# Audio tower kernel: input frames loaded first, weight preparation placed behind stages of the first pair of clips, first scores ahead of the second pair's frames

## The chip, the core and the metric

The kernel runs on one core of one Trainium2 chip. The core has five engines that run side by side, each with a queue of its own: TensorE (PE, matrix products), VectorE (DVE), ScalarE (ACT), GpSimd (POOL) and SyncE (SP, which here issues all DMA transfers). The metric is the device time of one execution in microseconds (us). Of the kernel before there are three timed runs with a median of 2086.43 us, and one further execution that the hardware profiler recorded.

## The reference, cut to what matters

```python
h = cos_transform(frames(x))                  # 32 clips, 313 frames of 128 samples each
h = h + attention(layernorm(h))               # scores, softmax, sum over the 313 frames of a clip
h = h + ffn(layernorm(h), ...)                # experts chosen by keys, below

q = (hs @ Wq.T + bq).reshape(b, s, 8, 64)     # 8 heads
q = (q - mean) / sqrt(var + 1e-5) * ln_g + ln_b
s0 = l2norm(q[..., :32]) @ l2norm(keys0).T    # 64 keys in each half
s1 = l2norm(q[..., 32:]) @ l2norm(keys1).T
# the 16 best of each half, the 16 best of their sums, softmax over them,
# then gelu(hs . down[e]) * weight, summed over up[e]
```

So there are weights that depend on no input clip: `Wq` with its mean over each head taken out, products of `Wq` and the keys, sums with `ln_g`, `ln_b` and `bq`. The kernel prepares them once.

## The kernel before, in words

The 32 clips are worked on in 16 pairs. A pair has 626 rows (frames), which are cut into 5 tiles of 128 rows. Each engine has its program written out by hand, in the order that the function `drive` gives; all engines walk the same order, and semaphores alone tie them together. There is no planner.

`drive` knows three kinds of pieces, each with a place `(t, p)`, `t` from -1 to 4 and `p` from 0 to 3:

- `front(j, t, p)`: the stages of pair `j` before its tiles. `(-1,3)`: transpose the frames (`xT`), the cosine product (`hc`), sums of squares (`ss1`). `(0,1)` to `(0,3)`: reciprocal roots by three Newton steps on POOL (`newton1`), scaled rows `xns`, their transpose `xnT`, and the attention products `S0`; `(1,0)`: `S1`. ACT takes their exponentials `E`. `(1,1)`: the products `O` of `E` and `xns`; `(1,3)`: DVE makes `h2c` from them. `(2,0)`: ACT takes the squares of `h2c` (`ss2`) and writes `h2n`; then POOL's `newton2`, ACT's `hid`, and at `(2,2)` PE's transposes `hT` and the products `P0`; `(3,0)`: `P1`. ACT squares them (`sq`). `(3,2)`: the variance products `VAR`. `(3,3)`: DVE and POOL turn them into standard deviations. `(4,0)`: PE transposes these (`ST0`, `ST1`), ACT copies them (`stdT`).
- `slot(k, t, p)`: the tiles' work. PE's `scores` at `p = 1` make the scores of the next tile; ACT copies them (`sraw`); DVE finds the best keys with long rows of MAX8, MATCH_REPLACE8 and FIND_INDEX8, and its first instruction of a tile is a copy called `mark`, at L1013. The other stages of a tile follow two to five tiles later.
- `late(t, p)`: work on weights that stands between the fronts of pair 0 only.

Before the loop each engine has a `setup()`. On PE it waits for all 19 loads (`loaded`), then transposes `Wq` into the buffer `U` and `down` into `QB` (L378, L380), transposes `bq` (L383) and the normalised keys (L387), and waits for `weights_ready`. DVE's `setup` takes out means and multiplies by `ln_g` and `ln_b`, POOL's holds a Newton step for the keys, ACT's copies the results (L578 to L587). Two `late` steps then make `WK`, the product of weights and keys (PE L544 to L553, ACT L738 to L742), and `bKs`, its bias (DVE L1117 to L1123, PE L562, ACT L745). DVE's `late(0,2)` makes sums called `WB`, `Bc2` and `C2`.

Several small weight buffers lie inside one large buffer, so the profile calls them all `alpha`. SP issues the 19 weight loads first and then the first pair's frames:

```python
            for dst, src in loads:
                sp.dma_start(dst, src).then_inc(s["loaded"], 16)
            ...
            load_x(0)
            drive(sp, slot, front, lambda t, p: None)
```

The start of `drive`, the same for every engine, is this:

```python
            for t in range(-1, NT):
                for p in range(4):
                    front(0, t, p)
                    late(t, p)
            front(1, -1, 2)
            front(1, -1, 3)
            slot(-1, NT - 1, 1)
```

`slot(-1, NT - 1, 1)` is where PE makes the scores of tile 0 of pair 0. After it come the pairs, `slot(k, t, p)` with `front(k + 1, t, p)` behind each.

Of the kernel before, what the change touches and what calls it, by code (L numbers as in the profile page):

```python
# [21 lines left out]
NT = 5  # L22
# [57 lines left out]
def build(nc, x, Wq, bq, ln_g, ln_b, keys0, keys1, down, up, ident_d, dct_d, indc_d, sel_d, row8_d, sel3_d, out):  # L80
# [4 lines left out]
    with ctx:  # L85
# [34 lines left out]
        kxh = sb("kxh", [64, 2])  # L120
# [115 lines left out]
        names = """loaded zeroed wqT_full bmean_full wmean_full wcT_full bqc_in_full gbq_full bm_half bqT_full kss_part  # L236
# [32 lines left out]
        def drive(eng, slot, front, late):  # L269
# [7 lines left out]
            front(1, -1, 2)  # L277
            front(1, -1, 3)
            slot(-1, NT - 1, 1)
# [21 lines left out]
        def _(sp):  # L301
            for i in range(3):
                sp.sem_inc(out_stored[i], 16)
            loads = [(ident[:], ident_d), (dct[:], dct_d), (sel3[:], sel3_d),
# [9 lines left out]
            for dst, src in loads:  # L314
                sp.dma_start(dst, src).then_inc(s["loaded"], 16)

            def load_x(j):

                if isinstance(j, int) and j == 0:
                    sp.wait_ge(s["zeroed"], 1)  # L320
                else:
                    sp.wait_ge(f_full[1], len(F_USES[1]) * (j - 1) + 1)
# [42 lines left out]
            load_x(0)  # L365
            drive(sp, slot, front, lambda t, p: None)
# [5 lines left out]
        def _(pe):  # L372
            mm = nc.tensor.matmul

            def setup():
                pe.wait_ge(s["loaded"], 16 * 19)
                for c in range(4):
                    last = nc.tensor.transpose(U[:, 128 * c:128 * c + 128], wq_in[:, c, :], ident[:])  # L378
                last.then_inc(s["wqT_full"], 1)
                nc.tensor.transpose(QB[0][:, 0:128], down_in[:], ident[:]).then_inc(s["dT_full"], 1)  # L380
                pe.wait_ge(s["bqc_in_full"], 1)
                for c in range(4):
                    last = mm(QB[1][:, c:c + 1], bqB[0:1, 128 * c:128 * c + 128], ident[0:1, 0:1], start=True, stop=True)  # L383
                last.then_inc(s["bqT_full"], 1)
                pe.wait_ge(s["kn_full"], 4)
                for i in range(4):
                    last = nc.tensor.transpose(SC[:, 64 * i:64 * i + 64], kp[:, i, :], ident[0:64, 0:64])  # L387
                last.then_inc(s["kbT_full"], 1)
                pe.wait_ge(s["weights_ready"], 5)
# [10 lines left out]
            def front(j, t, p):  # L400
                if (t, p) == (-1, 3):
                    for b in range(2):
# [138 lines left out]
            def late(t, p):  # L541
                if (t, p) == (-1, 2):
# [5 lines left out]
                if (t, p) == (0, 2):  # L548
# [7 lines left out]
                if (t, p) == (1, 2):  # L556
# [11 lines left out]
            setup()  # L568
# [606 lines left out]
```

## Time and profile before

| what | us |
|---|---|
| median of three runs | 2086.43 |
| lowest and highest of them | 2086.29, 2089.64 |
| the profiled execution, its own time | 2086.99 |
| span of the profiled execution, first to last instruction | 2085.2 |
| DVE busy in it | 1925.5 (92%) |
| PE busy in it | 1701.8 (82%) |
| POOL busy in it | 1554.2 (75%) |
| ACT busy in it | 1217.5 (58%) |

A row of the timeline gives the start, the time from the first start to the last end of the instructions put together in it, the engine, the line of the kernel, the operation, the buffers written and read, the shapes, how many, and in brackets how long the engine stood idle before and what ended that. Engine busy shares are means over the whole execution; the first 100 us, in which the weights and the first pair are prepared, look different from the rest.

### The profile page before, as it was taken

To read this page: it belongs to the slowest core of one execution; us is meant where nothing else is said; L and a number is where in the kernel's file an instruction comes from. 1 tells how busy PE (TensorE), PEld (TensorE's weight loads), DVE (VectorE), ACT (ScalarE), POOL (GpSimd) and SP (SyncE) were. 2 spreads that over 40 slices of the span, in tenths; PEclk is the share of its full clock that TensorE was granted. 3 is DMA by queue.
4 is the path that set the end of the run, shared out by engine and by line. 5 is a ranking of instruction groups with operands and counts; after the bars stand their busy time and mean duration, and the time that the engine had idled before them with its cause. 6 is when DMAs were issued, how large, how long until landed. Compare 5 with 4: busy or idle time off the path is not lost.

```text
span 2085.2 us, 48099 instructions
## 1 busy us (share of the span) xinstructions
PE 1701.8 (82%) x11423; PEld 1296.2 (62%) x11423; DVE 1925.5 (92%) x15878; ACT 1217.5 (58%) x3851; POOL 1554.2 (75%) x2561
## 2 busy tenths in 40 slices
PE   5567888888889898898888898888988989788766
PEld 3335576756767576675667667565765757566556
DVE  3299999999999999999999999999999999999992
ACT  3345656666565566655566665666665556665454
POOL 2238787886878788787878868788787767878765
PEclk9676878768787777877788678876878777787666
DMA  1000000000000000000000000000000000000000
GB/s 35 13 9 2 19 7 8 20 6 19 6 19 7 6 19 9 19 6 18 8 6 19 9 17 9 13 12 6 19 7 19 9 9 16 7 13 9 6 6 11
DMA packets 46672, 24.86 MB, mean 12 GB/s; under 512 B 4955, under 2 KB 46116, under 8 KB 46390
## 3 DMA queue, kind: packets, MB, share of 16 engines
q1 hardware_dynamic: 46390, 21.80, 3.7%
q8 instruction: 92, 1.51, 0.3%
q14 instruction: 190, 1.56, 0.3%
HBM read 11.52 MB, written 10.26 MB: 10 GB/s over the span
## 4 chain that ended last, share of the span: by engine, by line
PE 38%; DVE 30%; ACT 16%; POOL 9%; issue 5%; SPq 0%; another core or an unknown queue 0%; DMA 0%; POOLq 0%; DVEq 0%; ACTq 0%
PE QB L531 8%; DVE alpha L1046 5%; PE FB L449 5%; PE FB L440 4%; PE SC L480 4%; ACT WD L732 4%; DVE idx L1030 4%; DVE idx L1033 4%; DVE hrest L1024 3%; PE QB L519 3%; ACT hi L672 3%; PE FB L421 3%; DVE vals L1028 2%; DVE vals L1021 2%; POOL sa L762 2%
## 5 line engine op out<-in xcount | busy, mean ns | idle before, releaser
L892 POOL TENSOR_TENSOR bw<-beta,wp 128x1024 bf16<-128x1024 bf16 x240 | 508.1, 2148 | 117.2 <-ACT wp L718 117.2
L531 PE MATMUL QB<-bw,alpha 128*128 128x48 bf16 x5120 | 555.0, 278 | 32.2 <-issue 32.2
L531 PEld LDWEIGHTS QB<-bw,alpha 128*128 128x128 bf16 x5120 | 523.1, 151 | 73.9 <-issue 65.5
L732 ACT ACTIVATE WD<-QB 32x96 f32<-32x96 f32 x1280 | 307.7, 240 | 76.4 <-PE QB L531 65.1
L1046 DVE TENSOR_SCALAR alpha<-hi 128x1024 bf16<-128x1024 bf16 x640 | 276.0, 501 | 0.0
L480 PE MATMUL SC<-WK,hidT 128*128 128x512 f32 x320 | 223.2, 787 | 50.6 <-ACT stdT L664 43.7
L1030 DVE FIND_INDEX8 idx<-vals,sraw 128x8 uint32<-128x64 f32 x1280 | 250.9, 219 | 0.0
L1033 DVE FIND_INDEX8 idx<-vals,hrest 128x8 uint32<-128x64 f32 x1280 | 250.7, 220 | 0.0
L1024 DVE MATCH_REPLACE8 hrest<-vals,sraw 128x64 f32<-128x64 f32 x1280 | 249.6, 208 | 0.0
L840 POOL TENSOR_TENSOR ci<-idxf 128x64 f32<-128x64 f32 (+3 forms) x400 | 124.3, 347 | 135.8 <-DVE beta L1052 135.6
L725 ACT ACTIVATE ofin<-QB 128x128 f32<-128x128 f32 x80 | 22.2, 278 | 281.0 <-PE QB L531 278.3
L840 POOL TENSOR_TENSOR cs<-vs 128x64 f32<-128x64 f32 (+3 forms) x400 | 170.6, 463 | 6.3
L884 POOL TENSOR_TENSOR Ye<-ci,m 128x432 bf16<-128x432 f32 x80 | 174.6, 2183 | 0.0
L1021 DVE MAX8 vals<-sraw 128x8 f32<-128x64 f32 x1280 | 169.2, 209 | 0.0
L1028 DVE MAX8 vals<-hrest 128x8 f32<-128x64 f32 x1280 | 167.2, 207 | 0.0
L712 ACT ACTIVATE sraw<-SC 128x1024 f32<-128x1024 f32 x80 | 83.2, 1040 | 96.6 <-PE SC L481 95.9
L498 PE MATMUL U<-wp,minusb 128*128 128x256 bf16 x160 | 51.6, 323 | 107.3 <-ACT wp L715 75.9
L480 PEld LDWEIGHTS SC<-WK,hidT 128*128 128x128 f32 x320 | 71.7, 244 | 108.5 <-issue 51.7
L440 PE MATMUL FB<-hidTn,WcT 128*128 128x313 f32 x256 | 111.0, 585 | 34.4 <-ACT sq L653 23.4
L672 ACT ACTIVATE hi<-EB,cdig 128x256 bf16<-128x256 f32 x320 | 125.0, 475 | 23.8 <-PE EB L491 22.7
L519 PE MATMUL QB<-upR,Gd 128*128 128x128 f32 x640 | 130.9, 370 | 4.5 <-issue 4.2
L449 PE MATMUL FB<-indc,sq 128*128 128x24 f32 x640 | 126.1, 344 | 0.7 <-ACT sq L653 0.7
(205 smaller groups left out, 3963.5 us busy)
## 6 DMA issues: line engine op xcount, KB each, us to landing
res<-h_scratch SPq DMA_DIRECT2D x80, 64.0 KB, 1.8
xin<-in_x SPq DMA_DIRECT2D x32, 128.0 KB
h_scratch<-h2n SPq DMA_DIRECT2D x32, 128.0 KB
out<-ofin SPq DMA_DIRECT2D x64, 64.0 KB, 1.5
h_scratch<-h2n SPq DMA_DIRECT2D x32, 28.5 KB
out<-ofin SPq DMA_DIRECT2D x16, 57.0 KB
xin<-in_x SPq DMA_DIRECT2D x32, 28.0 KB
xin<-in_x SPq DMA_DIRECT2D x32, 0.2 KB
```

Of the source, the lines that this page charges most:

```text
L449: mm(bank[:, 40 * tt:40 * tt + 24], sq[:, c, cols], indc[:, c, :], start=(c == 0), stop=(c == 3))
L480: mm(SC[:, cols], hidT[:, t1, :], WK[:, cols], start=True, stop=False)
L531: last = mm(bank[:, 48 * u:48 * u + 48], alpha[:, buf, a, :, 8 * p + u], bwv[:, :, a, :, 8 * p + u], start=(a == 0), stop=(a == 1))
L732: last = A(WD[r, RING[(t - 4) % NT], :, 8 * p:8 * p + 8], blocks[r, :, :, g], ACT.Copy)
L840: last = tt(o, a0, a1, ALU.add)
L892: last = tt(bw[:, buf, NY * i:NY * i + NY, :], beta[:, buf, :, :], wp[:, buf, i, :].unsqueeze(1).to_broadcast([128, NY, 256]), ALU.mult)
L1021: V.max(vals[:, buf, i, 0:8], raw[i]).then_inc(chain, 1)
L1024: V.match_replace(rest[i], vals[:, buf, i, 0:8], raw[i], -1e30).then_inc(chain, 1)
L1028: V.max(vals[:, buf, i, 8:16], rest[i]).then_inc(chain, 1)
L1030: V.max_index(idx[:, buf, i, 0:8], vals[:, buf, i, 0:8], raw[i]).then_inc(chain, 1)
L1033: last = V.max_index(idx[:, buf, i, 8:16], vals[:, buf, i, 8:16], rest[i])
L1046: last = V.tensor_scalar(a8[:, :, :, xx, :], h8, BASE + float(NY * xx), None, ALU.is_equal)
```

## The change

The frames of pair 0 are loaded right behind the identity and the cosine matrix, which have a semaphore of their own (`head_loaded`), and ahead of the other 17 loads. PE's and DVE's `setup` go from the start into `late` steps of pair 0, ACT's too, and POOL's Newton step for the keys; the other `late` steps move to later places. The scores of the first tile stand ahead of the frames of pair 1.

```diff
             front(1, -1, 2)
+            slot(-1, NT - 1, 1)
             front(1, -1, 3)
-            slot(-1, NT - 1, 1)
...
-            for dst, src in loads:
-                sp.dma_start(dst, src).then_inc(s["loaded"], 16)
+            for dst, src in ((ident[:], ident_d), (dct[:], dct_d)):
+                sp.dma_start(dst, src).then_inc(s["head_loaded"], 16)
...
                 if isinstance(j, int) and j == 0:
-                    sp.wait_ge(s["zeroed"], 1)
+                    sp.wait_ge(s["xin_zeroed"], 1)
...
             load_x(0)
+            for dst, src in loads:
+                sp.dma_start(dst, src).then_inc(s["loaded"], 16)
...
             def front(j, t, p):
                 if (t, p) == (-1, 3):
+                    if j == 0:
+                        pe.wait_ge(s["head_loaded"], 32)
...
             def late(t, p):
-                if (t, p) == (-1, 2):
+                if (t, p) == (0, 2):
+                    pe.wait_ge(s["loaded"], 16 * 17)
+                    for c in range(4):
+                        last = nc.tensor.transpose(U[:, 128 * c:128 * c + 128], wq_in[:, c, :], ident[:])
+                    last.then_inc(s["wqT_full"], 1)
+                    nc.tensor.transpose(QB[0][:, 0:128], down_in[:], ident[:]).then_inc(s["dT_full"], 1)
+                if (t, p) == (1, 2):
+                    pe.wait_ge(s["bqc_in_full"], 1)
+                    for c in range(4):
+                        last = mm(QB[1][:, c:c + 1], bqB[0:1, 128 * c:128 * c + 128], ident[0:1, 0:1], start=True, stop=True)
+                    last.then_inc(s["bqT_full"], 1)
+                    pe.wait_ge(s["kn_full"], 4)
+                    for i in range(4):
+                        last = nc.tensor.transpose(SC[:, 64 * i:64 * i + 64], kp[:, i, :], ident[0:64, 0:64])
+                    last.then_inc(s["kbT_full"], 1)
+                    pe.wait_ge(s["weights_ready"], 5)
+                if (t, p) == (1, 3):
                     for c in range(4):
                         nc.tensor.transpose(U[:, 128 * c:128 * c + 128], WgT[:, 128 * c:128 * c + 128], ident[:])
...
-                if (t, p) == (0, 2):
+                if (t, p) == (2, 0):
                     pe.wait_ge(s["wgn_full"], 1)
...
-                if (t, p) == (1, 2):
+                if (t, p) == (2, 3):
                     pe.wait_ge(s["wk_full"], 1)
                     pe.wait_ge(s["bk_steps"], 8)
...
-            setup()
             drive(pe, slot, front, late)
...
             def front(j, t, p):
                 if (t, p) == (-1, 3):
+                    if j == 0:
+                        act.wait_ge(s["zeroed"], 2)
...
             def late(t, p):
-                if (t, p) == (0, 0):
+                if (t, p) == (1, 3):
+                    setup()
+                if (t, p) == (2, 0):
                     act.wait_ge(s["wgn_psum"], 1)
...
-                if (t, p) == (1, 0):
+                if (t, p) == (2, 1):
                     act.wait_ge(s["wk_psum"], 1)
...
-                if (t, p) == (2, 0):
+                if (t, p) == (3, 1):
                     act.wait_ge(s["bks_psum"], 1)
...
-                pool.wait_ge(s["kseed_full"], 1)
-                newton(ky[:], kxh[:], ka[:], c15[0:64, 0:2], s["knewton"], 0)
+
+            def late(t, p):
+                if (t, p) == (0, 1):
+                    pool.wait_ge(s["kseed_full"], 1)
+                    newton(ky[:], kxh[:], ka[:], c15[0:64, 0:2], s["knewton"], 0)
...
             def late(t, p):
-                if (t, p) == (0, 2):
+                if (t, p) == (0, 1):
+                    setup()
+                if (t, p) == (2, 1):
...
-                if (t, p) == (1, 0):
+                if (t, p) == (2, 2):
```

ACT's queue at the start of the program, with the waits that each instruction carries. Before, a function table is loaded and the weights are copied (`KB`, `DT`, `bqc`, `identb`, `minusb` and a small buffer inside `alpha`) ahead of the frames:

```order
1 L578 ACT_TABLE_LOAD
2 L578 ACTIVATE KB<-SC 128x256 [waits kbT_full]
3 L580 ACTIVATE DT<-QB 128x128 [waits dT_full]
4 L582 ACTIVATE bqc<-QB 128x4 [waits bqT_full]
5 L583 ACTIVATE identb<-ident 128x128
6 L584 ACTIVATE minusb<-ident 128x128
7 L587 ACTIVATE alpha<-alpha 9x243 [waits zeroed,weights_ready]
8 L601 ACTIVATE xT<-FB 128x313 [waits f0_full]
```

And now:

```order
1 L606 ACT_TABLE_LOAD [waits f0_full]
2 L606 ACTIVATE xT<-FB 128x313 [waits zeroed]
3 L606 ACTIVATE xT<-FB 128x313 [waits f1_full]
4 L596 ACTIVATE xns,ss<-FB 128x128 [waits f0_full]
5 L596 ACTIVATE xns,ss<-FB 128x128
```

The frames come first. The table load, which carried no wait, now carries the wait for the first transposed clip (`f0_full`).

Further on in ACT's queue, around the squares of `h2c` (L593 before, L596 now; `hid,ss` is what they write). Before:

```order
35 L742 ACTIVATE WK<-SC 128x1024 [waits wk_psum]
36 L593 ACTIVATE hid,ss<-h2c 128x128 [waits h2c_full]
37 L593 ACTIVATE hid,ss<-h2c 128x128
...
42 L636 ACTIVATE h2n<-h2c,hcs 128x128 x2
43 L636 ACTIVATE h2n<-h2c,hcs 57x128
...
46 L745 ACTIVATE bKs<-SC 81x1024 [waits bks_psum]
47 L642 ACTIVATE hid<-h2c,sy 128x128 [waits newton2]
```

And now:

```order
27 L581 ACTIVATE KB<-SC 128x256 [waits kbT_full]
...
32 L590 ACTIVATE alpha<-alpha 9x243 [waits zeroed,weights_ready]
33 L596 ACTIVATE hid,ss<-h2c 128x128 [waits h2c_full]
...
42 L641 ACTIVATE h2n<-h2c,hcs 57x128
43 L745 ACTIVATE alpha<-U 128x512 [waits wgn_psum]
44 L746 ACTIVATE alpha<-EB 128x36
45 L647 ACTIVATE hid<-h2c,sy 128x128 [waits newton2]
...
50 L749 ACTIVATE WK<-SC 128x1024 [waits wk_psum]
51 L653 ACTIVATE hidTn<-FB 128x313 [waits f0_full]
```

The copies of `setup`, the first of them waiting for PE's `kbT_full`, now stand between the exponentials and the squares, and `WK` stands behind `hid`.

PE's queue from the products `O` (written from `xns` and `E`) to the products `P` (from `hidTn` and `WcT`). Before:

```order
40 L429 MATMUL FB<-xns,E 128x129 x5
41 L429 MATMUL FB<-xns,E 57x129 x3
42 L562 MATMUL SC<-alpha 81x512 [waits identb_full,bk_steps,wk_full]
43 L562 MATMUL SC<-alpha 81x512 x5
44 L397 MATMUL FB<-ident,hid 128x128 [waits hid_full,h2c_full]
...
50 L440 MATMUL FB<-hidTn,WcT 128x313 [waits hidTn_full] x2
51 L440 MATMUL FB<-hidTn,WcT 128x313 [waits hidTn_full,sq_full] x6
```

And now:

```order
32 L539 MATMUL QB<-ident,alpha 128x1 [waits bqc_in_full]
...
34 L543 MATMUL SC<-ident,alpha 128x64 [waits kn_full]
...
36 L548 MATMUL U<-ident,alpha 128x128 [waits weights_ready]
...
38 L550 MATMUL EB<-ident,alpha 128x9 x4
39 L555 MATMUL SC<-KB,alpha 128x256 [waits wgn_full]
...
41 L557 MATMUL QB<-KB,alpha 9x256 x4
42 L383 MATMUL FB<-ident,hid 128x128 [waits hid_full,h2c_full]
...
49 L428 MATMUL FB<-hidTn,WcT 128x313 [waits hidTn_full,sq_full] x2
50 L566 MATMUL SC<-alpha 81x512 [waits identb_full,bk_steps,wk_full]
```

Between `O` and `hT` there now stand the transposes of `bq` and the keys, those of the weights, and the eight products of `WK`; the products of `bKs` stand in the middle of `P`.

## Rows read from the trace of the kernel before

**Rows 1.** Busy time by stretch: one pair's length, then the next (us, instructions, clock).

```profile
core 0: us, PE busy (x) PEld busy (x) DVE busy (x) ACT busy (x) POOL busy (x), PEclk, DMA share, GB/s
...
1052.80:1174.30 121.50, 103.61 (x716) 80.10 (x715) 118.61 (x992) 76.13 (x242) 96.25 (x159) 0.80 0.04 12
1174.30:1298.50 124.20, 107.42 (x708) 80.97 (x708) 121.07 (x992) 74.98 (x239) 95.54 (x159) 0.74 0.04 12
```

**Rows 2.** Who waited for whom, DVE: us in total, times, longest.

```profile
DVE v L983 <- PE FB L450: 37.8, 15, 21.6
```

**Rows 3.** Timeline of DVE in the first 110 us.

```profile
13.38 0.22 DVE L916 TENSOR_TENSOR ksq<-kin 64x64 f32<-64x64 f32 x1 [13.38 <-DMA upR<-in_L_ffn_expert_up]
...
30.71 0.17 DVE L958 TENSOR_SCALAR sv<-ss 128x6 f32<-128x6 f32 x1 [9.37 <-ACT xns L593]
...
37.61 0.68 DVE L1117 CAST alpha<-QB 9x512 bf16<-9x512 f32 x1 [2.68 <-PE QB L553]
...
92.59 0.15 DVE L1013 COPY mark<-ident 128x1 f32<-128x1 f32 x1 [9.61 <-ACT sraw L712]
...
97.79 0.16 DVE L958 TENSOR_SCALAR sv<-ss 128x6 f32<-128x6 f32 x1
```

**Rows 4.** Timeline of SP's DMA issues in the first 14 us.

```profile
1.84 0.40 SPq L315 DMA_DIRECT2D alpha<-in_sel  x1
...
8.55 1.82 SPq L315 DMA_DIRECT2D upR<-in_L_ffn_expert_up  x4
...
12.62 0.26 SPq L330 DMA_DIRECT2D xin<-in_x  x1
```

**Rows 5.** Timeline of PE, first pair, and three places of the second.

```profile
15.91 1.86 PE L383 MATMUL QB<-ident,alpha 1*128 1x1 f32 x8 [1.18 <-DVE alpha L928]
21.39 0.69 PE L387 MATMUL SC<-ident,alpha 64*128 64x64 f32 x4 [3.61 <-DVE alpha L952]
...
24.35 1.88 PE L397 MATMUL FB<-ident,xin 128*128 128x128 f32 x6
...
31.72 3.78 PE L551 MATMUL SC<-KB,alpha 128*128 128x256 f32 x8 [1.96 <-ACT alpha L739]
...
42.89 6.17 PE L429 MATMUL FB<-xns,E 128*128 128x129 f32 x36
49.00 1.49 PE L562 MATMUL SC<-alpha 9*81 9x512 bf16 x6
56.21 1.85 PE L397 MATMUL FB<-ident,hid 128*128 128x128 f32 x6 [5.73 <-ACT hid L642]
...
102.73 1.85 PE L397 MATMUL FB<-ident,xns 128*128 128x128 f32 x6 [7.63 <-ACT xns L615]
...
110.06 1.12 PE L480 MATMUL SC<-WK,hidT 128*128 128x512 f32 x2
...
179.82 2.05 PE L480 MATMUL SC<-WK,hidT 128*128 128x512 f32 x2 [0.79 <-issue]
```

**Rows 6.** DMA issues by line: KB each, median us from issue to landing.

```profile
res<-h_scratch SPq DMA_DIRECT2D x80, 64.0 KB, 1.8
```

**Rows 7.** Timeline of ACT, first pair, and one row of the second.

```profile
0.73 1.28 ACT L578 ACT_TABLE_LOAD   x1 [0.73 <-PEq L1165]
...
30.99 0.59 ACT L738 ACTIVATE alpha<-U 128x512 f32<-128x512 f32 x1
...
50.26 0.31 ACT L593 ACTIVATE hid<-h2c 128x128 f32<-128x128 f32 x1 [2.07 <-DVE h2c L974]
...
51.15 1.84 ACT L636 ACTIVATE h2n<-h2c,hcs 128x128 f32<-128x128 f32 x6
...
81.96 0.26 ACT L664 ACTIVATE stdT<-FB 81x128 bf16<-81x128 f32 x1
...
184.46 1.06 ACT L712 ACTIVATE sraw<-SC 128x1024 f32<-128x1024 f32 x1 [4.74 <-PE SC L481]
```

**Rows 8.** Busy time by stretch (columns as in rows 1): setup; bias products.

```profile
13.00:24.00 11.00, 5.10 (x23) 4.09 (x24) 7.61 (x20) 1.43 (x6) 4.37 (x12) 1.00 0.04 11
...
35.40:43.00 7.60, 7.47 (x28) 3.06 (x28) 4.83 (x8) 5.26 (x14) 0.00 (x0) 1.00 0.00 0
```

More of the change, by code:

```diff
@@ L233, in build @@
         FB = [pb(f"FB{i}", [128, 512]) for i in range(2)]
-        names = """loaded zeroed wqT_full bmean_full wmean_full wcT_full bqc_in_full gbq_full bm_half bqT_full kss_part
+        names = """loaded head_loaded xin_zeroed zeroed wqT_full bmean_full wmean_full wcT_full bqc_in_full gbq_full bm_half bqT_full kss_part
             kseed_full knewton kn_full kbT_full dT_full weights_ready x_full xT_copied ss1_full sv1 seed1_full
@@ L303, in _ @@
                 sp.sem_inc(out_stored[i], 16)
-            loads = [(ident[:], ident_d), (dct[:], dct_d), (sel3[:], sel3_d),
+            loads = [(sel3[:], sel3_d),
                      (indc[:], indc_d.rearrange("p (c h) -> p c h", h=24)), (sel[:], sel_d), (row8[:], row8_d),
@@ L373, in _ @@
             mm = nc.tensor.matmul
[L375 to L389, printed above, removed]
             def transposes(name, j, src, rows_done):
@@ L739, in late @@
                     A(BmT[:].rearrange("p c h -> p (c h)"), EB[:, 0:36], ACT.Copy).then_inc(s["wgn_full"], 1)
-                if (t, p) == (1, 0):
+                if (t, p) == (2, 1):
                     act.wait_ge(s["wk_psum"], 1)
                     A(WK[:], SC[:], ACT.Copy).then_inc(s["wk_full"], 1)
-                if (t, p) == (2, 0):
+                if (t, p) == (3, 1):
                     act.wait_ge(s["bks_psum"], 1)
                     A(bKs[:], SC[0:81, :], ACT.Copy).then_inc(s["bks_full"], 1)
-            setup()
             drive(act, slot, front, late)
@@ L765, in setup @@
             def setup():
-                nc.gpsimd.memset(xin[:], 0.0)
+                nc.gpsimd.memset(xin[:], 0.0).then_inc(s["xin_zeroed"], 1)
                 nc.gpsimd.memset(ss[0][:], 1.0)
@@ L896, in _ @@
             setup()
-            drive(pool, slot, front, lambda t, p: None)
+            drive(pool, slot, front, late)
         @block.vector
@@ L912, in setup @@
             def setup():
-                dve.wait_ge(s["loaded"], 16 * 19)
+                dve.wait_ge(s["loaded"], 16 * 17)
                 dve.wait_ge(s["zeroed"], 1)
@@ L1123, in late @@
                         V.tensor_tensor(bk[:, 2, cols], bkr[:, cols], bk[:, 1, cols], ALU.subtract).then_inc(step, 1)
-            setup()
             drive(dve, slot, front, late)
```

## The prediction

> **What bounds the kernel now.** I read the busy time by stretch first. From the second pair on, a pair takes 121.5 or 124.2 us, and DVE is busy for 118.6 or 121.1 of them [rows 1]: in the steady part DVE sets the pace. The list of waits agrees: DVE's largest one is for the variance products, 37.8 us in 15 times, but 21.6 of them are one wait in the first pair [rows 2]; the other 14 are 1.2 us each. So what can be gained lies before DVE's steady work starts, that is before the first `mark`, at 92.59 [rows 3]. From there on the code is the same in both kernels, instruction for instruction, but for line numbers and the place of pair 1's frames. My reading: the end moves by what the first `mark` moves, less what DVE then has to wait for.
>
> In those 92.59 us one chain runs through the first pair: frames, `xT`, `hc`, `ss1`, `xns`, `S`, `O`, `h2c`, `ss2`, `hid`, `P`, `VAR`, `stdT`, scores, `sraw`. In front of it stands the weight setup: DVE and PE sit until 13.4 for the last load [rows 3], and PE reaches the frames at 24.35 [rows 5]. Behind it stand the frames of pair 1: `stdT` is done at 81.96 + 0.26 = 82.22 [rows 7], the first `mark` comes 10.37 later.
>
> **The change part by part.** I give the shift of the first `mark` as a sum.
>
> (a) Frames first. SP issues the frames in the place where the 17 loads began, 1.84, instead of 8.55 + 1.82 = 10.37 [rows 4]. The last of the six frame issues starts at 12.62, so now at 12.62 - 8.53 = 4.09. Landing is not shown for them. The nearest row is 1.8 from issue to landing for 64 KB [rows 6], which gives 5.9. The far end is the last weight load: four issues in 1.82, the last at 9.9, seen by DVE at 13.38, so 3.5, which gives 7.6; it had more in the queue beside it. I take 6.3, near the first. PE starts `xT` at 6.3 instead of 24.35: **-18.0**, between -18.5 and -16.8.
>
> (b) The table load. Before, it ran at 0.73 and nobody needed it [rows 7]. Now it carries the wait for `f0_full`, so ACT loads 1.28 while the first clip already waits. A part hides behind the second clip's transposes: **+1.0**, between 0 and 1.3.
>
> (c) From `ss1` to the start of `O`. Before, 30.71 to 42.89 is 12.18, with the `WK` products in PE's way. The same stretch in pair 1, with an idle PE ahead of it (7.63) and no weights, is 97.79 to 110.06, or 12.27, where `S` is done and PE goes on to the next scores [rows 3, 5]. **+0.1**. The weights now have to stay hidden here. Their loads are issued 2.5 later, so the last is seen by 13.4 + 2.5 = 15.9; the transposes of `Wq` and `down` take some 1.5 of PE, until 17.4. PE needs `xnT` at 6.3 + 6.4 + 1.0 + (102.73 - 97.79) = 18.6 [rows 3, 5]. The cover is 1.2 us, and each microsecond beyond it would go straight into the sum. DVE's 7.61 of setup and POOL's 4.37 for the keys [rows 8] follow `newton1`; they end by about 24, while DVE's next chain work, `h2c`, comes behind 29, and PE asks for the keys at 32. These cost nothing.
>
> (d) From the end of `O` to `ss2`. Before, `O` ends at 42.89 + 6.17 = 49.06, and ACT goes on to `h2n` at 51.15: 2.09 [rows 5, 7]. Now ACT's copies of `setup` stand ahead of the squares, and they wait for `kbT_full`, which PE makes behind `O`: 1.86 for `bq` and 0.69 for the keys [rows 5], then 1.43 of ACT [rows 8], then the squares of both clips, 0.89 each (50.26 to 51.15). With 0.2 for hand-overs that is 6.0, or 4.7 if PE, just out of `O`, does its part in half the time. I take 5.0: **+2.9**, between +2.6 and +3.9.
>
> (e) From `h2n` to `hT`. Before: 51.15 to 56.21, 5.06. Now ACT writes `h2n` (1.84), copies `U` and `EB` (30.99 to 31.72, 0.73), and only then PE may make `WK`, which lasted 31.72 to 37.61, 5.89 [rows 3, 5, 7]; `hT` is queued behind it. Sum 8.46: **+3.4**. `newton2` and `hid` on POOL and ACT fit beside. `WK` partly at the higher clock takes off up to 2, at the lower throughout it adds about 1: +1.4 to +4.4. ACT's `WK` copy (1 us) falls beside `hT`.
>
> (f) From `hT` to `stdT`. Before, 82.22 - 56.21 = 26.01. Now the `bKs` products (1.49) [rows 5] stand inside `P`, and they wait for DVE's eight steps, 4.83 [rows 8], which start when `WK` ends. PE reaches them some 4 to 6 us behind `hT`, so the wait is 0 to 1. Against this, PE comes to `P` without an idle stretch (before: 5.73), so `P` may run faster. **+1.0**, between -1.0 and +3.0. ACT's copy of `bKs` falls in its idle time before `ST`.
>
> (g) First scores. Pair 1's `xT` and `hc` leave the place between `stdT` and the scores. What is left: scores with an idle array ahead and the copy. In pair 1 that took 184.46 + 1.06 - 179.82 = 5.70 [rows 5, 7], with 0.1 for the hand-over 5.8, against 10.37: **-4.6**, between -5.4 and -4.2.
>
> Sum: -18.0 + 1.0 + 0.1 + 2.9 + 3.4 + 1.0 - 4.6 = **-14.2**. All good ends give -20.3, all bad ends -8.3.
>
> What follows the first `mark`: DVE needs pair 1's `ss1` 97.79 - 92.59 = 5.2 behind it [rows 3]. PE now starts those frames as the scores end, 1.2 before the `mark`, and frames to `ss1` took 30.71 - 24.35 = 6.36. That is 5.2 as well: even, with a wait of 0 to 0.4. I charge nothing. The second scores come behind pair 1's `hc` in PE's queue, and DVE works 13 us on the first tile, so they are covered.
>
> The Trainium skill's page "TensorE: Matmul & The Clock Gate", in its section "HAM oscillation — how this bites in real kernels", says that idle stretches between bursts send the array back to half rate and that each next burst starts slow; this speaks against spreading the weights over the first pair. The trace shows both levels: the same two products take 1.12 us at 110.06, behind `S`, and 2.05 at 179.82, behind a wait [rows 5]. By the page alone, each burst behind a gap would start slow, which in this sum is the upper end of (d), (e) and (f) together, about 4 us more than I take.
>
> **The rivals.** *Half rate.* New gaps on PE (before `xnT`, before `WK`) keep the array at 1.2 instead of 2.4 GHz through `S` and `O`; before, they ran at a granted clock of 1.00 up to 43 [rows 8]. `O` would take 12.3 instead of 6.17 and `WK` 1 more: -14.2 + 7.2 = -7.0, 2079.4. Against it: pair 1's `S` too follows an idle PE and needs no more in sum (c).
>
> *Given back.* Pair 1's frames come late and DVE waits for `ss1`. If its chain started only after ACT had done its copy and were as slow as the lower clock makes it, up to the whole 4.6 of (g) returns: 2076.8.
>
> *Long pairs (slower).* Pairs come in two lengths, 121.5 and 124.2, with the same 992 DVE instructions, which are themselves 2.5 us longer in the second kind [rows 1]. Of 14 lengths from pair 1 to pair 14, eight are short and six long, alternating from the third on. A new phase at the start could leave the steady part in the long kind throughout: eight times 2.7 is 21.6, so -14.2 + 21.6 = +7.4, 2093.8. It decides from seven more long pairs on (+4.7). Against it: the alternation sets in by itself after two short pairs. The mirror case, all short, is six times 2.7 = 16.2 more gain: 2056.
>
> *Not what it says.* The weight loads, now behind the frames, land later than the 1.2 of cover in (c) allows, PE's queue stands before `xnT`, and the gain of (a) is put off. At 3 us later than I take, 1.8 are lost, 2074; to lose all, they would have to land 15 us late, which no row suggests.
>
> **How the numbers follow.** The span of the profiled execution is 2085.2, its own time 2086.99, 1.8 around it that does not change; the median of the runs is 0.56 below that time. I take the shift off the median: 2086.43 - 14.2 = 2072.2, so 2072. Chances: forecast with its ends 0.70, half rate 0.12, given back 0.05, all short 0.05, not what it says 0.02, long pairs 0.06. The ends of the sum give 2066 to 2078; half rate carries it to 2080. This range leaves out the all-short and the long pairs. A difference of 0.2%, 4.2 us, is about what a measurement of this kernel can tell from none (its three runs lie 3.35 apart). Faster by more than that: 0.91; within: 0.03; slower: 0.06.
>
> **What would show it.** In the trace of the changed kernel: `xT` at 6 to 7.5; a table load of 1.28 behind it; `O` at about 26 with 6.2; ACT idle before `KB` until PE has done the keys; `hT` behind `WK` at about 46; `stdT` at 72 to 73; the first `mark` near 78; after it no DVE wait over 0.5 for `ss1`; and the same two pair lengths. It would be wrong if `O` took over 9 us, if the loads of weights held PE past 19, or if the first `mark` moved and the end did not.

## The result, and the profile of the changed kernel

The changed kernel takes 2076.25 us (median of five runs, 2073.37 to 2079.99) and the kernel before 2087.10 (five runs, 2086.29 to 2089.64). The ratio is 0.9945 with a 95% interval of 0.9933 to 0.9957, so it is 10.85 us faster (9.0 to 14.0 by the interval). Forecast were 2072 and 14.2 us of gain; the time lies inside the range, the gain is 3.4 us short of the forecast. By the time alone this could also be the "given back" rival (2076.8); the rows below tell the two apart.

The first `mark` of DVE is where the change is settled. It stood at 92.59 [rows 3]; now the timeline of DVE in the changed kernel (start, us, engine, line, operation, buffers; in brackets the idle time ahead and what ended it) reads:

```profile
13.06 0.17 DVE L967 TENSOR_SCALAR sv<-ss 128x6 f32<-128x6 f32 x1 [13.06 <-ACT xns L596]
...
14.57 0.22 DVE L925 TENSOR_TENSOR ksq<-kin 64x64 f32<-64x64 f32 x1 [1.06 <-DMA upR<-in_L_ffn_expert_up]
...
66.65 0.20 DVE L992 TENSOR_SCALAR v<-FB 128x40 f32<-128x40 f32 x1 [16.87 <-PE FB L438]
...
81.31 0.15 DVE L1022 COPY mark<-ident 128x1 f32<-128x1 f32 x1 [4.97 <-ACT sraw L717]
...
86.51 0.16 DVE L967 TENSOR_SCALAR sv<-ss 128x6 f32<-128x6 f32 x1
```

The first `mark` is at 81.31, that is 11.28 earlier, and the median moved by 10.85. Pair 1's sums of squares are taken up at 86.51, 5.20 behind the `mark` as before, and the row has no bracket: DVE didn't wait for them. DVE's wait for the variance products, 21.6 at its longest [rows 2], is 16.9 now. Two pairs of the steady part have the lengths that they had [rows 1]. The busy time by stretch (us, then busy time and instructions of PE, weight loads, DVE, ACT and POOL, the granted clock, DMA share, GB/s):

```profile
1041.90:1163.50 121.60, 103.73 (x716) 80.07 (x715) 118.48 (x991) 75.97 (x241) 99.11 (x159) 0.80 0.04 12
1163.50:1287.60 124.10, 107.25 (x708) 80.89 (x707) 121.08 (x992) 74.98 (x239) 95.39 (x159) 0.74 0.04 12
```

PE's timeline shows how the first pair now runs, and answers to [rows 5]:

```profile
5.64 1.85 PE L383 MATMUL FB<-ident,xin 128*128 128x128 f32 x6 [5.64 <-DMA xin<-in_x]
...
14.59 1.12 PE L533 MATMUL U<-ident,alpha 128*128 128x128 f32 x4 [2.47 <-DMA upR<-in_L_ffn_expert_up]
...
18.33 1.85 PE L383 MATMUL FB<-ident,xns 128*128 128x128 f32 x6 [2.40 <-ACT xns L620]
20.11 6.39 PE L409 MATMUL FB<-xT 128*128 128x313 f32 x12
26.45 6.17 PE L417 MATMUL FB<-xns,E 128*128 128x129 f32 x36
...
39.42 3.47 PE L555 MATMUL SC<-KB,alpha 128*128 128x256 f32 x8 [3.72 <-ACT alpha L746]
42.81 1.90 PE L557 MATMUL QB<-KB,alpha 128*9 128x256 f32 x8
44.64 1.20 PE L383 MATMUL FB<-ident,hid 128*128 128x128 f32 x6
...
55.79 1.87 PE L437 MATMUL FB<-indc,sq 128*128 128x24 f32 x8 [0.66 <-ACT sq L658]
57.49 0.59 PE L438 MATMUL FB<-WB,hidTn 128*128 128x16 f32 x2
...
75.72 2.05 PE L468 MATMUL SC<-WK,hidT 128*128 128x512 f32 x2 [0.83 <-ACT stdT L669]
```

The frames reach PE at 5.64 instead of 24.35. The weights are there at 14.59, and PE still waits 2.40 for `xns` behind them: the loads are hidden. Behind `O` come the weight products, `hT` at 44.64 and the scores at 75.72. The row to look at twice is 55.79: the variance products (`VAR`), eight matmuls and then two, five times. Here each of the five times takes 1.87 and 0.59. In the trace of before the first three took 1.04 and 0.37 each.

ACT's timeline, beside [rows 7]: the table load has moved onto the chain, and the weight copies (`KB` first) wait behind `O`.

```profile
6.67 1.28 ACT L606 ACT_TABLE_LOAD   x1 [6.67 <-PE FB L383]
...
34.03 0.38 ACT L581 ACTIVATE KB<-SC 128x256 f32<-128x256 f32 x1 [6.97 <-PE SC L543]
...
36.97 1.84 ACT L641 ACTIVATE h2n<-h2c,hcs 128x128 f32<-128x128 f32 x6
...
75.31 0.26 ACT L669 ACTIVATE stdT<-FB 81x128 bf16<-81x128 f32 x1
```

### The profile page after: what moved, and what is told of

It reads as the page before. It is cut to its first block, busy times and chain, and to the rows that moved or that the text cites. A ratio compares the mean times of both kernels' runs of the same rounds, so it can differ in the third digit from the quotient of the medians.

```text
span 2074.4 us, 48101 instructions
## 1 busy us (share of the span) xinstructions
PE 1715.9 (83%) x11423; PEld 1304.3 (63%) x11423; DVE 1927.2 (93%) x15878; ACT 1215.0 (59%) x3851; POOL 1543.9 (74%) x2561
## 4 chain that ended last, share of the span: by engine, by line
PE 41%; DVE 27%; ACT 18%; POOL 8%; issue 5%; another core or an unknown queue 0%; SPq 0%; DMA 0%; POOLq 0%; DVEq 0%; ACTq 0%
PE QB L519 9%; PE FB L437 5%; DVE alpha L1055 5%; PE SC L468 5%; ACT WD L737 4%; PE FB L428 4%; PE QB L507 4%; DVE idx L1039 3%; DVE idx L1042 3%; DVE hrest L1033 3%; ACT hi L677 3%; PE FB L409 3%; PE FB L417 3%; DVE vals L1037 2%; DVE vals L1030 2%
## 5 line engine op out<-in xcount | busy, mean ns | idle before, releaser
L468 PE MATMUL SC<-WK,hidT 128*128 128x512 f32 x320 | 228.3, 804 | 52.5 <-ACT stdT L669 41.7
L849 POOL TENSOR_TENSOR cs<-vs 128x64 f32<-128x64 f32 (+3 forms) x400 | 161.9, 440 | 6.3
L437 PE MATMUL FB<-indc,sq 128*128 128x24 f32 x640 | 130.7, 352 | 0.7 <-ACT sq L658 0.7
```

Source lines behind the costliest of these rows:

```text
L437: mm(bank[:, 40 * tt:40 * tt + 24], sq[:, c, cols], indc[:, c, :], start=(c == 0), stop=(c == 3))
L468: mm(SC[:, cols], hidT[:, t1, :], WK[:, cols], start=True, stop=False)
L849: last = tt(o, a0, a1, ALU.add)
```

## The experiments

Every kernel below is the changed kernel with one edit, unless its text says another. To compare them I read the same stages from each timeline: `O` (its start on PE), `VAR` (its start), how long the variance products take until DVE takes them up, the first `mark`, and the median. What lies behind the first `mark`, up to the end of the span, is 1992.4 to 1995.4 in all thirteen profiles. A profile shows one execution of a kernel, which need not be like its median one.

| kernel | `O` | `VAR` | it takes | first `mark` | median | ratio to before, 95% interval |
|---|---|---|---|---|---|---|
| before | 42.89 | 66.08 | 7.2 | 92.59 | 2087.10 | |
| before, again | 41.90 | 64.98 | 7.5 | 91.47 | 2088.69 (one run) | |
| changed | 26.45 | 55.79 | 10.9 | 81.31 | 2076.25 | 0.9945 (0.9933 to 0.9957) |
| changed, again | 24.93 | 53.95 | 8.7 | 77.45 | 2075.94 | 0.9942 (0.9929 to 0.9954) |
| scores first alone | 42.62 | 65.02 | 8.7 | 88.53 | 2084.76 | 0.9987 (0.9978 to 0.9996) |
| frames first alone | 27.22 | 56.58 | 10.9 | 86.58 | 2081.23 | 0.9969 (0.9957 to 0.9981) |
| bias products behind | 27.31 | 54.74 | 9.2 | 78.49 | 2075.59 | 0.9938 (0.9924 to 0.9952) |
| table load early | 24.32 | 53.57 | 8.5 | 76.81 | 2073.57 | 0.9938 (0.9925 to 0.9952) |
| filler products | 27.00 | 55.34 | 7.3 | 77.40 | 2074.49 | 0.9936 (0.9924 to 0.9949) |
| keys ahead of `O` | 27.53 | 51.18 | 7.3 | 73.24 | 2071.03 | 0.9921 (0.9907 to 0.9936) |
| these edits together | 26.35 | 48.74 | 8.7 | 72.23 | 2067.39 | 0.9898 (0.9883 to 0.9912) |
| array kept busy | 23.47 | 52.87 | 10.9 | 78.50 | 2073.94 | 0.9941 (0.9928 to 0.9954) |
| together and kept busy | 25.24 | 47.65 | 6.8 | 69.19 | 2065.55 | 0.9897 (0.9882 to 0.9911) |

The kernel before had medians of 2087.56, 2089.07 and 2088.08 beside the three sets of experiments (the first four, the next four, the last three). Runs of one kernel lie up to 8.4 us apart, and I read nothing from medians less than 3 us apart unless the intervals part them; the `mark` is the finer reading, but of one execution.

### The scores first, alone

The kernel before with this one exchange:

```diff
             front(1, -1, 2)
-            front(1, -1, 3)
             slot(-1, NT - 1, 1)
+            front(1, -1, 3)
```

> The kernel before with one edit: the first scores stand ahead of pair 1's frames, nothing else. Theory (the end follows the first mark of VectorE): the first mark comes 4.6 us earlier, at about 88.0, and the run is 4 to 5 us shorter than before. Rival (given back): pair 1's frames are now late, VectorE waits for ss1 of pair 1 behind its first 5 us of scanning, and of the 4.6 us less than 2 are left at the end.

Measured: 2.8 us by the medians (0.8 to 4.6 by the interval). In DVE's timeline:

```profile
88.53 0.15 DVE L1013 COPY mark<-ident 128x1 f32<-128x1 f32 x1 [5.08 <-ACT sraw L712]
...
93.73 0.16 DVE L958 TENSOR_SCALAR sv<-ss 128x6 f32<-128x6 f32 x1
```

From the end of `stdT` to the `mark` it is 5.84 here, 10.37 before. The second row has no wait. So term (g) is there in the trace, and the wait for `ss1` that the "given back" rival needs did not occur. How much arrives at the end is known only roughly: the median of 2.8 lies between the 4 to 5 us expected and the rival's less than 2, and the interval reaches into both. The `mark` came 4.1 earlier than in the first profile of the kernel before and 2.9 earlier than in the second; `VAR`, which the edit doesn't touch, took 8.7 here and 7.2 and 7.5 there.

### The frames first, alone

The changed kernel with the first scores put back behind pair 1's frames:

```diff
             front(1, -1, 2)
-            slot(-1, NT - 1, 1)
             front(1, -1, 3)
+            slot(-1, NT - 1, 1)
```

> The changed kernel with the first scores put back behind pair 1's frames; frames first and weights behind stages of the first pair stay. Theory: the first mark comes 4.6 us later than in the changed kernel, at about 86 (6.6 us before that of the kernel before), and the run is 6 to 7 us shorter than the kernel before. Rival (given back): as the order of the scores was worth nothing at the end, the run is as short as the changed kernel, about 11 us under the kernel before.

The median moved by 6.3 and the first `mark` by 6.0. The variance products ran slowly here too (10.9). With the 2.8 of the other half the sum is 9.1 beside 10.85 measured for both. The two halves add up within the spread.

### The bias products behind `VAR`

The products for `bKs`, and ACT's copy of them, go from the middle of `P` to a place behind `VAR`:

```diff
-                if (t, p) == (2, 3):
+                if (t, p) == (3, 3):
                     pe.wait_ge(s["wk_full"], 1)
...
-                if (t, p) == (3, 1):
+                if (t, p) == (3, 3):
                     act.wait_ge(s["bks_psum"], 1)
```

> The changed kernel with the bias products bKs on TensorE moved from between P0 and P1 to behind the variance products, where TensorE idles 7.5 us, and ScalarE's copy of them moved with it. Theory (the stop for bKs inside P both costs its own 2.3 us and lets the clock fall before the variance products): P runs through, the variance stage takes 7 to 8 us instead of 10.9, the first mark comes 4 to 6 us earlier than in the changed kernel, at about 76, and the run is as much shorter. Rival (the clock falls there whatever stands in P): only the 2.3 us go, the variance stage stays at 10.9, and the first mark is at about 79.

`P` became one run of 5.51 without a gap, yet the `mark` came only to 78.49, since the products for `WK` were slow (3.78 and 3.05) and `VAR` fell to the lower rate after its first tile. The median is 0.7 below the changed kernel's, which tells nothing. The theory is a miss: removing the gap did not keep the rate up through `VAR`, which took 9.2, neither the 7 to 8 of the theory nor the rival's 10.9. The 2.3 us of the bias products themselves are there: from `hT` to `VAR` it is 7.77 here and 10.01 in the second profile of the changed kernel below, where `P` runs at the same rate, so 2.2 less.

### The table load early

One activation more on ACT, ahead of the first copy, on an element that is overwritten later, so that the table load no longer waits for the frames:

```diff
                     if j == 0:
                         act.wait_ge(s["zeroed"], 2)
+                        A(xns[:, 0, 0, 0:1], ss[0][:, 0:1], ACT.Copy)
```

> The changed kernel with one copy of a single column on ScalarE ahead of the frames, which waits for the cleared buffers alone, so that the function table is loaded at 0.73 us as before, and not behind the first transposed clip. Theory: xT to ss1 falls from 7.4 to 6.4 us, the first mark comes 1.0 us earlier, at 80.3, the run 1 us shorter if the clock's levels fall on the same stages. Rival: the stages behind it absorb the 1 us (the weight loads, seen at 14.5, hold TensorE and xnT does not start earlier), and the first mark stays within 0.3 us of 81.3.

ACT's timeline, and DVE's first row:

```profile
0.73 1.28 ACT L604 ACT_TABLE_LOAD   x1 [0.73 <-PEq L1176]
...
6.69 0.43 ACT L607 ACTIVATE xT<-FB 128x313 f32<-128x313 f32 x1 [2.53 <-PE FB L383]
```

```profile
12.03 0.17 DVE L968 TENSOR_SCALAR sv<-ss 128x6 f32<-128x6 f32 x1 [12.03 <-ACT xns L596]
```

From `xT` on PE (5.71 here) to these sums it is 6.32, about as before the change (6.36), where the changed kernel needs 7.42. So term (b) is 1.06 (7.42 less 6.36) and all of it is the load. The `mark` came 4.5 earlier than in the first profile of the changed kernel, more than the load can give; the next run shows why.

### The changed kernel again

No edit.

> The changed kernel itself once more, with a new profile. In its first profile the variance stage took 10.9 us and S 6.4 us. Theory A (the weights inside the first pair put the array at its lower level there): again 10 to 11 us and a first mark within 1 us of 81.3. Theory B (where the granted clock rises and falls differs from run to run, and the first profile drew a poor place): stage times differ by 2 us or more, the variance stage anywhere between 7 and 11, and the first mark moves with them.

The same program has its first `mark` at 77.45 in this execution, 3.86 earlier than in the first. PE's timeline shows where:

```profile
19.79 5.21 PE L409 MATMUL FB<-xT 128*128 128x313 f32 x12
24.93 6.17 PE L417 MATMUL FB<-xns,E 128*128 128x129 f32 x36
...
50.56 2.73 PE L428 MATMUL FB<-hidTn,WcT 128*128 128x313 f32 x8
53.95 1.04 PE L437 MATMUL FB<-indc,sq 128*128 128x24 f32 x8 [0.66 <-ACT sq L658]
...
56.18 1.77 PE L437 MATMUL FB<-indc,sq 128*128 128x24 f32 x8
57.77 0.59 PE L438 MATMUL FB<-WB,hidTn 128*128 128x16 f32 x2
```

`S` takes 5.21 instead of 6.39, the second half of `P` 2.73 instead of 3.86, and `VAR` runs its first two tiles at the higher rate, its last three at the lower. The granted clock of the stretch ahead of `VAR` and of `VAR`, first in the first profile of the changed kernel, then in this one:

```profile
42.40:52.70 10.30, 8.79 (x35) 3.97 (x34) 4.83 (x8) 5.51 (x13) 0.00 (x0) 1.00 0.00 0
52.70:66.70 14.00, 13.25 (x54) 11.89 (x54) 0.05 (x1) 3.11 (x6) 0.00 (x0) 0.50 0.00 0
```

```profile
42.70:53.90 11.20, 9.09 (x34) 4.19 (x32) 4.82 (x8) 5.90 (x12) 0.00 (x0) 1.00 0.00 0
53.90:62.70 8.80, 8.67 (x50) 8.59 (x50) 0.04 (x1) 1.57 (x3) 0.00 (x0) 0.64 0.00 0
```

1.00 is 2.4 GHz, 0.50 is 1.2. In the first profile the clock fell at 52.7, ahead of `VAR`; in the second at 56.3, inside it. The clock had risen at 42.4 and 42.7, and from there on PE had the same products in the same order with the same short gaps (0.4 and 0.94) in both; only further back its waits differed (3.72 and 3.09 ahead of `WK`). The place of the fall against the work differs from run to run. The difference is not lost further on: what lies behind the `mark` is 1993.1 and 1993.9, and the two profiled executions took 2076.25 and 2073.11. The first is the median of its set of five, the second the fastest of its six, and the medians of the two sets (2076.25, 2075.94) agree. So by these times the first trace is nearer to the usual execution.

### Filler products between `P` and `VAR`

Products into a buffer that nobody reads at that time are put between the chunks of `P` and between the tiles of `VAR`; the result isn't touched by them:

```diff
+            def fill(n):
+                for _ in range(n):
+                    mm(U[:, 0:405], identb[:], stdin[:].rearrange("p t i j h -> p (t i j h)"), start=True, stop=True)
...
+                        if j == 0:
+                            fill(2 if (b, c) == (0, 3) else 1)
...
+                        if j == 0 and tt < NT - 1:
+                            fill(1)
```

> The changed kernel with products that nobody reads put on TensorE into a free buffer: one of 405 columns behind each of the eight P products of the first pair (two behind the fourth) and one between the five tiles of the variance products. Theory (the variance stage is long because the array falls to its lower level when P is held up): with the array busy, the clock is granted in full through P and most of the variance products, their stage takes 6 to 8 us though four fillers of 0.2 to 0.4 us stand in it, and the first mark comes 2 to 4 us earlier than in the changed kernel. Rival (nothing but the products themselves sets the time): the stage grows by the fillers, to 12 us, and the first mark is 1 to 2 us later.

```profile
57.82 0.96 PE L443 MATMUL FB<-indc,sq 128*128 128x24 f32 x8
...
58.85 0.33 PE L379 MATMUL U<-stdin,identb 128*128 128x405 bf16 x1
59.02 0.96 PE L443 MATMUL FB<-indc,sq 128*128 128x24 f32 x8
...
60.44 1.74 PE L443 MATMUL FB<-indc,sq 128*128 128x24 f32 x8
```

Four of the five tiles now run at the higher rate, and the stage with four fillers more in it takes 7.3 instead of 10.9. The clock stood at 1.00 from 43 to 60. The `mark` came 3.9 earlier than in the first profile, but that is where the second profile without fillers has it too, and the median (1.5 lower) is within the spread. That the fillers keep the clock up is not shown: in the next experiment the same stage, without a filler, also has its first tiles at the higher rate and takes 7.3. Nor is it shown that they make the kernel faster.

### The keys ahead of `O`

PE makes `bq` and the keys ahead of `O`, so that ACT can do its copies while `O` runs, and ACT copies `U` and `EB` ahead of `h2n`:

```diff
-                if (t, p) == (1, 2):
+                if (t, p) == (1, 0):
                     pe.wait_ge(s["bqc_in_full"], 1)
...
                     last.then_inc(s["kbT_full"], 1)
+                if (t, p) == (1, 2):
                     pe.wait_ge(s["weights_ready"], 5)
...
+                    if isinstance(j, int) and j == 0:
+                        act.wait_ge(s["wgn_psum"], 1)
+                        A(WgN[:].rearrange("p c d -> p (c d)"), U[:], ACT.Copy)
+                        A(BmT[:].rearrange("p c h -> p (c h)"), EB[:, 0:36], ACT.Copy).then_inc(s["wgn_full"], 1)
...
-                if (t, p) == (1, 3):
+                if (t, p) == (1, 0):
                     setup()
```

> The changed kernel with two edits in the order of the first pair: TensorE transposes bq and the keys ahead of O and not behind it, so that ScalarE's weight copies run while O runs, and ScalarE copies the transposed weights ahead of h2n and not behind it. Theory (ScalarE's order holds squares and WK): O starts 1.5 to 2.5 us later, O's end to the end of the squares falls from 4.3 to 2.1 us, the WK products start 1.8 us earlier behind the squares; in sum the first mark comes 2 to 3 us earlier at equal clock. Rival (newton2 and hid were the longer branch all along): hT does not move, and only the 0.6 us of the first part show.

```profile
27.53 6.17 PE L417 MATMUL FB<-xns,E 128*128 128x129 f32 x36
...
36.50 1.99 PE L556 MATMUL SC<-KB,alpha 128*128 128x256 f32 x8 [1.86 <-ACT alpha L642]
38.42 1.90 PE L558 MATMUL QB<-KB,alpha 128*9 128x256 f32 x8
41.65 0.61 PE L383 MATMUL FB<-ident,hid 128*128 128x128 f32 x3 [1.33 <-ACT hid L652]
...
53.40 1.05 PE L437 MATMUL FB<-indc,sq 128*128 128x24 f32 x8
...
54.52 1.34 PE L437 MATMUL FB<-indc,sq 128*128 128x24 f32 x8
```

`O` comes 1.1 later for it, but PE waits only 1.86 for the copies (3.72 in the changed kernel), makes `WK` in 3.8 instead of 5.3, and `hT` starts at 41.65 instead of 44.64. From the end of `O` to `hT` it is 7.95 here, 12.02 in the first profile of the changed kernel and 7.15 before the change. At `hT` PE now waits for ACT's `hid`, so the weights are off the chain at this point and POOL's `newton2`, ahead of `hid`, is on it. Part of the earlier `mark` is again the clock: `VAR` takes 7.3. `mark` 73.24, median 2071.03: 5.2 below the changed kernel's first median and 4.9 below the one measured beside it. It is the largest gain of a single edit, though its interval still meets that of the changed kernel beside it (0.9907 to 0.9936, 0.9929 to 0.9954): what terms (d) and (e) cost can largely be had back. The profiled execution (2068.56) is the fastest of its six.

### These edits together

Bias products behind, table load early and keys ahead of `O` in one kernel.

> The changed kernel with the edits of the early table load, the bias products behind the variance products, the keys ahead of O and the weight copy ahead of h2n together. Theory (the first mark sets the end): table load 1.0, bias products 2.3, keys and copies 2 to 3, in sum the first mark 5 to 6 us earlier than in the changed kernel, at 75 to 76 at equal clock, and the run 5 us shorter, 15 to 17 us under the kernel before. Rival (the steady part gives it back: pairs come in a short and a long kind, and an earlier start only changes which kind comes when): the first mark moves so, the run is not more than 2 us shorter than the changed kernel.

`mark` 72.23, median 2067.39, ratio 0.9898 (0.9883 to 0.9912). 8.6 below the changed kernel measured beside it; the intervals do not meet. So the rival, in which the steady part gives the gain back, did not come.

### The kernel before, again

No edit.

> The kernel before once more, for a second profile of it. If the places where the granted clock rises and falls differ from run to run in this kernel too, its first mark differs from 92.6 by 1 us or more and the stages S, O, P and the variance products by as much; if they are fixed in this kernel, the first mark is within 0.5 us of 92.6.

The first `mark` is at 91.47, 1.12 earlier than in the first profile. 0.64 of that is there at the start, where the last weights are seen at 12.74 instead of 13.38. `S` (4.18), `O`, `P` and `VAR` (7.5) take what they took, to 0.3. So neither of the two cases that I had set apart came as written: the `mark` moved by more than 1, the stages by 0.3 at most. In the kernel before these two profiles differ by 1.12, in the changed one by 3.86. Two executions each are too few to call one of them the more variable.

### The array kept busy

Products that nobody reads are put in PE's two waits ahead of `xnT`, behind `hc` and behind the first weight transposes:

```diff
+                    if j == 0:
+                        for _ in range(2):
+                            mm(SC[:, 0:512], ident[:], xT[:, 0:512], start=True, stop=True)
...
                     nc.tensor.transpose(QB[0][:, 0:128], down_in[:], ident[:]).then_inc(s["dT_full"], 1)
+                    mm(SC[:, 0:512], ident[:], xT[:, 0:512], start=True, stop=True)
```

> The changed kernel with three products that nobody reads (512 columns, float32, into a free buffer): two on TensorE behind hc, while it waits for the weight loads, and one behind the transpose of down, while it waits for xns. Theory (S is slow since the array is idle ahead of it): xnT takes 1.2 us instead of 1.85 and S 4.2 to 4.6 instead of 5.2 to 6.4, O starts at 23.5 to 24.5, and the first mark comes about 2 us earlier than in the changed kernel at an equal clock further on. Rival (S is held by ScalarE's exponentials): S stays at 5.2 or more though xnT is quick.

```profile
17.88 0.61 PE L383 MATMUL FB<-ident,xns 128*128 128x128 f32 x3 [0.57 <-ACT xns L624]
...
19.30 4.22 PE L412 MATMUL FB<-xT 128*128 128x313 f32 x12
23.47 6.17 PE L420 MATMUL FB<-xns,E 128*128 128x129 f32 x36
...
52.87 1.87 PE L440 MATMUL FB<-indc,sq 128*128 128x24 f32 x8 [0.66 <-ACT sq L662]
```

`S` takes 4.22, as in the kernel before (4.18), and `O` starts at 23.47, 2.98 before that of the first profile. So the 6.39 of `S` was the lower rate after the idle array, and not ACT's exponentials. The granted clock has to be read with care here. The stretch from 20 to 27, in which `S` runs, in the first profile of the changed kernel and in the one with fillers (its first filler comes at 47):

```profile
20.00:27.00 7.00, 7.00 (x17) 3.32 (x17) 2.59 (x8) 3.49 (x7) 1.60 (x7) 1.00 0.00 0
20.00:27.00 7.00, 7.00 (x15) 3.06 (x15) 2.45 (x8) 3.37 (x7) 1.89 (x8) 0.58 0.00 0
```

`S` takes 6.39 in the one and 6.37 in the other, yet the clock is given as 1.00 and 0.58; here the times of the products say more than the clock of the stretch. But `VAR`, 30 us later, ran at the lower rate throughout (10.9 again), and the `mark` is at 78.50: of 2.98 us ahead at `O`, 2.81 are left at the `mark`, and against the second profile without this edit (77.45) there is no gain at all. The median, 2.3 lower, is within the spread.

### Together and kept busy

The edits together, with two of the three products of the last experiment (those behind `hc`, not the one behind the weight transposes) and without the fillers of `P` and `VAR`.

> All four edits of the eighth run and the two products behind hc that keep the array busy while the weights land. Theory: S falls from 6.4 to 4.2 to 5 us, the first mark comes 1.5 to 2.5 us earlier than in that run, at about 70, and the run is 1 to 2 us shorter still, some 19 to 23 us under the kernel before. Rival (it is idle again before xnT long enough): S stays at 6 us and nothing moves.

`S` takes 5.43, between the 4.2 of the last experiment and the 6.37 of the edits together. `mark` 69.19, median 2065.55, ratio 0.9897 (0.9882 to 0.9911). It beats both kernels: 22.5 us below the kernel before beside it (2088.08), some 10 us below the changed one, which was measured in another set. That it beats the version without the array kept busy (0.9898) is not shown.

## Why the forecast was right, and where it was short

By the steps of the prediction, with the shift that each was to give, and what the first and the second profile of the changed kernel gave against the first trace of before (against the second, each sum is 1.1 smaller):

| step | forecast | first profile | second profile |
|---|---|---|---|
| (a) frames first | -18.0 | -18.7 | -18.7 |
| (b) table load | +1.0 | +1.1 | +1.1 |
| (c) `ss1` to `O` | +0.1 | +1.2 | -0.3 |
| (d) end of `O` to `h2n` | +2.9 | +2.3 | +2.3 |
| (e) `h2n` to `hT` | +3.4 | +2.6 | +3.4 |
| (f) `hT` to `stdT` | +1.0 | +4.9 | +1.7 |
| (g) first scores | -4.6 | -4.6 | -4.5 |
| sum: shift of the first `mark` | -14.2 | -11.3 | -15.1 |

**What held.** The reading that the first pair's chain sets the end, and that the end follows the first `mark`: over thirteen profiles the `mark` moved by 23 us and what follows it by 3. Frames (a), table load (b), the copies and weight products behind `O` (d, e), the first scores (g): each within 0.8 of its term in both profiles, though (a), at -18.7, lies just beyond its near end of -18.5. The parts cancel in some measure, and that is luck: in the first profile (a), (d) and (e) came out 2.1 better than forecast, (c) and (f) 5.0 worse. The good ends add up to -20.8, not -20.3; the lower end of the range, 2066, stays. Pair 1's sums of squares came without a wait, so "given back" did not happen. The loads were seen at 14.57, ahead of the forecast 15.9, and behind the transposes of them PE stood 2.40 more for `xns`: "not what it says" fell. The pairs kept their two lengths but for three of 14 in the first profile and four in the second, which lie between them; five are long in each, beside six before, so neither the long-pairs rival nor its mirror came. Which pair is long differs from run to run, and the 15 lengths up to the last pair add up to 1818.8 to 1823.1 in all thirteen profiles, with no order by kernel.

**What was short: (f).** From `hT` to the end of `stdT` I expected 27.0 us, and the first profile has 30.93. Of the 4.9 that it took more than before, 1.3 lie ahead of `VAR`, and 3.7 in `VAR`, 10.86 instead of 7.20. Most of the 1.3 is the clock too, which fell at 52.7 inside `P`: its second half takes 3.86 there and 2.73 in the second profile, where `hT` to `VAR` is only 0.1 longer than before. So the forecast's own part of (f) did no worse than it said: the bias products with the gap of 0.94 ahead of them cost about what `P` won by running faster. That `VAR`, which the change doesn't touch, would run at the lower clock in all five tiles was not in the term, and not within its upper end (+3.0). A fall was already in the trace of before, inside `VAR`. PE's timeline there:

```profile
68.31 1.05 PE L449 MATMUL FB<-indc,sq 128*128 128x24 f32 x8
69.20 0.37 PE L450 MATMUL FB<-WB,hidTn 128*128 128x16 f32 x2
69.42 1.27 PE L449 MATMUL FB<-indc,sq 128*128 128x24 f32 x8
70.52 0.59 PE L450 MATMUL FB<-WB,hidTn 128*128 128x16 f32 x2
70.95 1.88 PE L449 MATMUL FB<-indc,sq 128*128 128x24 f32 x8
72.66 0.59 PE L450 MATMUL FB<-WB,hidTn 128*128 128x16 f32 x2
```

The third tile is the last fast one, the fourth is slow in part, and the fifth in both parts (1.88 and 0.59). The fall needed to come only 4 us earlier against the work, and I didn't price that. That this is the clock and not a wait is shown by the same products at both levels, with no idle time between them: 1.04 and 0.37 a tile ahead of the fall, 1.87 and 0.59 in a stretch with a granted clock of 0.50.

**(c)** was short by the same cause, at a smaller price: `S` took 6.39 after an idle array (4.18 before), and 4.22 with the array kept busy. I argued from pair 1, where `S` comes behind an idle PE and costs nothing more; there `S` itself took 5.6, here 6.4 and 5.2. In the second profile the whole stretch of (c) is 0.3 shorter than before, so the term as it stands was short in the first alone. "Half rate" as a rival was wrong in its place: `O` kept 6.17 in every profile.

The Trainium skill's page "TensorE: Matmul & The Clock Gate", section "HAM oscillation — how this bites in real kernels", says that a burst behind a gap starts slow. The runs agree for `S` (6.39 behind a wait, 4.22 with the array kept busy). For the first `WK` products they agree in part: behind waits of 3.1 to 3.8 these took 3.43 to 3.78 in all seven profiles, behind waits of 1.9 to 2.0 anything from 1.99 to 3.78 in the other six. The first profile lost 3.7 in `VAR`, near the 4 us that this rule was said to cost; that is luck, as the 4 us were the room of (d), (e) and (f) for slow starts, and here the lower rate came behind `P`, not behind a gap as long as those.

**What stays open.** Two sets gave 10.85 and 13.1 us by their medians, and the two traces 11.3 and 15.1 by the first `mark`. The forecast of 14.2 lies between the traces; it is just outside the interval of the first set (9.0 to 14.0) and inside that of the second (9.6 to 14.8), so how short it was is itself not sharp. Whether a clock that usually falls early accounts for all that is missing, or a microsecond or two also goes in the steady part, where the lengths of pairs vary, these runs can't settle. What decides where the clock falls was not found.

## What to carry to other kernels

Before the steady part there is one chain; follow it stage by stage to the first instruction of the engine that sets the pace later, and what is taken off it there comes out at the end, here to within the 3 us by which the rest varies. Independent preparation should go where the chain's engine waits anyway, and each piece should be asked what it makes the next stage wait for: moving the weight work behind `O` cost 5 us, and making `bq` and the keys before `O`, with their copies during it, gave 3 to 5 back. Where a stage ran partly at the lower clock before, price it whole at both rates, even if the change doesn't touch it.

## What the runs showed that was not expected

The same program, run twice, had its clock fall at 52.7 and at 56.3 us, and its first `mark` at 81.31 and 77.45: a single profile doesn't measure the variance stage (10.9 and 8.7) better than by 2, nor this chain better than by 4.

Winning time early doesn't have to win it later: with the array kept busy, `O` began 1.46 ahead of that in the second profile, and the `mark` came 1.05 behind, since `VAR` took 10.9 instead of 8.7.

The function table load took over the wait of the activation behind it. It had stood in the program's first idle microseconds for free; with another instruction as the first activation it cost 1.06 us of chain, and one activation on a spare element brought it back to 0.73.
